# Two-bank last tile and an earlier, coarser x0 store in a recommendation tower

### What does this kernel compute?

```python
def rec(x0, W0, W1, W2):            # x0: 512 x 32 fields x 16, fp32
    xk, outs = x0, []
    for W in (W0, W1, W2):          # W0: 32x32x64, W1, W2: 32x64x64
        xk = relu(einsum('bmd,bhd,mhk->bkd', x0, xk, W))
        outs.append(sum(xk, axis=2))
    return concatenate(outs, axis=1)            # 512 x 192

e = stack([tbl_f[ids[:, f]] for f in range(32)], axis=1)
h = concatenate([rec(e, W0, W1, W2), dense_ctx], axis=1)   # 512 x 208
h = maximum(h @ W_top1 + b_top1, 0)             # 208 x 512
h = maximum(h @ W_top2 + b_top2, 0)             # 512 x 256
y = h @ W_top3                                  # 256 x 1
```

### What was edited?

The last tile's layer-2 sum is made as two sums, one for each pair, the second into a buffer of its own; top layer 1 takes both with the same weights. Its blocks lie in two banks (`m_ps`, and the bank of `y_ps` that the job before last has left), and blocks 2 and 3 are begun in front of the last unit of the last job. ScalarE makes the relus of one bank, VectorE those of the other, and layer 2 takes them in the order 0, 2, 1, 3; layer 2's two blocks go the same way, in `t_ps` and `x_ps`. `keep_warm(1)` goes. For tiles 1 to 3, x0 is transposed by eight matmuls with strided columns so that each partition holds 2 KB that are adjacent in `x0_dram`, and stored by four DMAs with runs of 2 KB instead of three with runs of 512 B. Tile 2 is transposed in front of unit 1 and tile 3 in front of unit 3, both formerly unit 5.

```diff
@@ -67,7 +67,7 @@
 GATHERS = {(1, 0): 11, (2, 0): 3, (1, 1): 11, (2, 1): 2, (1, 2): 11, (2, 2): 3, (1, 3): 10, (2, 3): 3, (1, 4): 10}
 assert sum(GATHERS.values()) == 2 * FIELDS
 
-TRANSPOSE_AT, DENSE_AT, MLP3_AT = 5, 4, 1
+TRANSPOSE_AT, DENSE_AT, MLP3_AT = {2: 1, 3: 3}, 4, 1
 
 
 
@@ -233,6 +233,12 @@
         x_ps = ctx.enter_context(nc.psum_tensor("x_ps", [P, 2, PC], F32))
         t_ps = ctx.enter_context(nc.psum_tensor("t_ps", [P, 4, P], F32))
         m_ps = ctx.enter_context(nc.psum_tensor("m_ps", [P, 4, P], F32))
+
+        LAST_BANK = JOBS[2, PAIRS - 2].bank
+        last1_ps = (m_ps, y_ps[:, LAST_BANK, :].rearrange("p (q b) -> p q b", b=P))
+
+        last_zin = emb[:, 0, 0:P]
+        last2_ps = (t_ps[:, 0, :], x_ps[:, 0, 0:P])
         ids_ps = x_ps.rearrange("p s c -> p (s c)")
 
         def turn_ps(n, half):
@@ -276,6 +282,10 @@
         h1_ready = sem("h1_ready")
         h2_mm = sem("h2_mm")
         h2_ready = sem("h2_ready")
+        last1_mm = sem("last1_mm")
+        last1_ready = [sem(f"last1_ready{n}") for n in range(2)]
+        last2_mm = sem("last2_mm")
+        last2_ready = [sem(f"last2_ready{n}") for n in range(2)]
         y_mm = sem("y_mm")
         y_copied = sem("y_copied")
         y_stored = sem("y_stored")
@@ -290,7 +300,7 @@
         w_loaded = [sem(f"w_loaded{n}") for n in range(2)]
         wt_loaded = sem("wt_loaded")
 
-        STORES = 3
+        FIRST_STORES, STORES = 3, 4
         block = ctx.enter_context(nc.Block())
 
         @block.sync
@@ -339,12 +349,12 @@
             sp.dma_start(dctx[:, :, :], dense_ctx.rearrange("(t p) n -> p t n", p=P)).then_inc(dctx_loaded, 16)
             load_weights(0)
 
-            sp.wait_ge(x0_stored, 16 * STORES)
+            sp.wait_ge(x0_stored, 16 * FIRST_STORES)
             for c in FIRST_LOADS:
                 load_tile(0, c // UNIT, c % UNIT, first_loaded if c == 0 else unit_loaded[slot_of(0, c // UNIT)])
             for p in range(1, PAIRS):
                 if p % 2 == 0:
-                    sp.wait_ge(x0_stored, 16 * STORES * (p // 2 + 1))
+                    sp.wait_ge(x0_stored, 16 * (FIRST_STORES + STORES * (p // 2)))
                 sp.wait_ge(z_made, JOBS[0, p - 1].units[-1].index + 1)
                 load_left(p)
                 for n, u in enumerate(LOAD_ORDER):
@@ -455,6 +465,24 @@
                     n += 1
                     for job in hooks.get(n, ()):
                         sums(*job)
+
+            def last_sum(part, p):
+
+                dve.wait_ge(xs_ready, JOBS[2, p].number + 1)
+                dve.wait_ge(h1_mm, TILES - 1)
+                dve.tensor_reduce(out=last_zin if part else zin[:, 2, :], in_=xs[:, ODD if part else 2, :].rearrange("p (d b) -> p b d", b=P),
+                                  op=ALU.add, axis=AX.X).then_inc(zin_ready, 1)
+
+            def last_top1():
+                dve.wait_ge(last1_mm, 2)
+                for m in range(2):
+                    dve.tensor_scalar(out=h1[:, 2 + m, :], in0=last1_ps[1][:, m, :], scalar1=bt1[:, 2 + m:3 + m], scalar2=0.0,
+                                      op0=ALU.add, op1=ALU.max).then_inc(last1_ready[1], 1)
+
+            def last_top2():
+                dve.wait_ge(last2_mm, 2)
+                dve.tensor_scalar(out=h2[:, 1, :], in0=last2_ps[1], scalar1=bt2[:, 1:2], scalar2=0.0,
+                                  op0=ALU.add, op1=ALU.max).then_inc(last2_ready[1], 1)
 
             def sums(layer, p):
 
@@ -509,8 +537,11 @@
             layer_units(2, p, 0, LATE, hooks={2: [(1, p)]})
             layer_units(1, p + 1, hooks={2: [(0, p + 1)]})
             layer_units(2, p, LATE, UNITS)
-            layer_units(2, p + 1, hooks={1: [(1, p + 1)], 2: [(2, p)]})
-            sums(2, p + 1)
+            layer_units(2, p + 1, hooks={1: [(1, p + 1)]})
+            last_sum(0, p)
+            last_sum(1, p + 1)
+            last_top1()
+            last_top2()
 
         @block.scalar
         def _(act):
@@ -539,15 +570,22 @@
 
             def store_x0(tile):
                 act.wait_ge(x0t_ready, tile + 1)
-                base = tile * X0ROWS * ROW
+                base, rest = tile * X0ROWS * ROW, X0ROWS - 2 * FIELDS
+                if tile == 0:
+                    for row in (0, FIELDS):
+                        act.dma_start(bass.AP(x0_dram, base + row * ROW, [[P, P], [8 * ROW, 4], [1, P]]), x0t[:, :, :]).then_inc(x0_stored, 16)
+                    act.dma_start(bass.AP(x0_dram, base + 2 * FIELDS * ROW, [[P, rest * DIM], [1, P]]), x0t[0:rest * DIM, 0, :]).then_inc(x0_stored, 16)
+                    return
                 for row in (0, FIELDS):
-                    act.dma_start(bass.AP(x0_dram, base + row * ROW, [[P, P], [8 * ROW, 4], [1, P]]), x0t[:, :, :]).then_inc(x0_stored, 16)
-                rest = X0ROWS - 2 * FIELDS
-                act.dma_start(bass.AP(x0_dram, base + 2 * FIELDS * ROW, [[P, rest * DIM], [1, P]]), x0t[0:rest * DIM, 0, :]).then_inc(x0_stored, 16)
+                    act.dma_start(bass.AP(x0_dram, base + row * ROW, [[CH, 2], [PC, 2 * FIELDS], [1, CH]]),
+                                  x0t.rearrange("p q b -> p (q b)")).then_inc(x0_stored, 16)
+                for up in range(2):
+                    act.dma_start(bass.AP(x0_dram, base + 2 * FIELDS * ROW + up * CH, [[PC, 2 * rest], [1, CH]]),
+                                  x0t[HID * up:HID * up + 2 * rest, :, :].rearrange("p q b -> p (q b)")).then_inc(x0_stored, 16)
 
             def copy_x0(tile):
                 act.wait_ge(x0_transposed, tile + 1)
-                act.wait_ge(x0_stored, 16 * STORES * tile)
+                act.wait_ge(x0_stored, 16 * (FIRST_STORES + STORES * (tile - 1)))
                 act.activation(x0t[:, :, :], t_ps[:, :, :], ACT.Copy).then_inc(x0t_ready, 1)
 
             def top1(n):
@@ -568,7 +606,7 @@
                 act.wait_ge(y_mm, n)
                 if n > 1:
                     act.wait_ge(y_stored, 16 * (n - 1))
-                act.activation(yrow[:, :], m_ps[0:1, 0, :], ACT.Copy).then_inc(y_copied, 1)
+                act.activation(yrow[:, :], m_ps[0:1, 3 if n == TILES else 0, :], ACT.Copy).then_inc(y_copied, 1)
                 act.wait_ge(y_copied, n)
                 act.dma_start(out[P * (n - 1):P * n, :].rearrange("b o -> o b"), yrow[:, :]).then_inc(y_stored, 16)
 
@@ -602,6 +640,15 @@
                 for half in range(2):
                     op = act.activation(dst[:, CH * half:CH * (half + 1)], turn_ps(n, half), ACT.Copy)
                 op.then_inc(turned, 1)
+
+            def last_top1():
+                act.wait_ge(last1_mm, 1)
+                for m in range(2):
+                    act.activation(h1[:, m, :], last1_ps[0][:, m, :], ACT.Relu, bias=bt1[:, m:m + 1]).then_inc(last1_ready[0], 1)
+
+            def last_top2():
+                act.wait_ge(last2_mm, 1)
+                act.activation(h2[:, 0, :], last2_ps[0], ACT.Relu, bias=bt2[:, 0:1]).then_inc(last2_ready[0], 1)
 
             copy_weights(0)
             copy_weights(1)
@@ -647,8 +694,8 @@
             top2(t)
             top3(t)
             evac(2, p + 1)
-            top1(TILES)
-            top2(TILES)
+            last_top1()
+            last_top2()
             top3(TILES)
 
         @block.tensor
@@ -684,6 +731,14 @@
                     pe.wait_ge(turned, len(TURNS))
                 pe.wait_ge(gathered[tile % 2], 16 * (len(COLD) if tile == 0 else FIELDS * (tile // 2 + 1) - (FIELDS - len(COLD)) * (tile % 2 == 0)))
                 pe.wait_ge(x0t_ready, tile)
+                if tile > 0:
+
+                    for n in range(DIM // 2):
+                        d = 4 * (n % 2) + n // 2
+                        op = pe.matmul(t_ps[HID * (d // 4):HID * (d // 4 + 1), d % 4, :], emb[:, tile % 2, d:FIELDS * DIM:DIM // 2], ident[:, :],
+                                       start=True, stop=True)
+                    op.then_inc(x0_transposed, 1)
+                    return
                 for q in range(4):
                     op = pe.transpose(t_ps[:, q, :], emb[:, tile % 2, P * q:P * (q + 1)], ident[:, :])
                 op.then_inc(x0_transposed, 1)
@@ -709,21 +764,37 @@
                                       unit is j.units[-1] and k == len(unit.tiles) - 1)
                     op.then_inc(contracted, 1)
 
-            def mlp1_begin(n):
-                pe.wait_ge(y_copied, n - 1)
-                pe.wait_ge(zin_ready, 3 * n - 1)
-                pe.wait_ge(dense_ready, n)
+            def last_mlp1_begin(half):
+                pe.wait_ge(y_copied, TILES - 1)
+                pe.wait_ge(zin_ready, 3 * TILES)
+                pe.wait_ge(dense_ready, TILES)
+                for m in (2 * half, 2 * half + 1):
+                    cols, to = slice(P * m, P * (m + 1)), last1_ps[m // 2][:, m % 2, :]
+                    pe.matmul(to, wt1d[:, cols], dense_t[:, :], start=m % 2 == 0, stop=False, skip_group_check=True)
+                    for lay in range(3):
```

(45 more changed lines are left out.)

### What did one profiled run look like?

The page is one execution under the profiler, slowest core; times in us unless marked ns, Lnnn a source line. Parts: engine busy times, 40 slices in busy tenths (PEclk is TensorE's granted clock), DMA queues, the critical chain, the costliest instruction groups (busy, mean ns, idle before and its releaser), DMA issues.

```text
span 373.5 us, 4537 instructions
## 1 busy us (share of the span) xinstructions
PE 337.8 (90%) x1774; PEld 142.9 (38%) x1774; DVE 298.7 (80%) x169; ACT 106.6 (29%) x207; POOL 293.5 (79%) x159
## 2 busy tenths in 40 slices
PE   5776878998997699999997899999998999998996
PEld 5666622332321133533341234433422344332445
DVE  6961159889985999899959999899689988995810
ACT  0002224247005500561037002630291016405102
POOL 5777787779988999889988998898366954699740
PEclk9896999999999999999999999999999999999999
DMA  6796999999799999999799999997999999900000
GB/s 151 180 275 172 216 256 251 250 214 278 204 246 248 248 256 259 252 246 239 185 243 241 249 251 260 260 261 194 246 248 247 249 250 251 252 26 1 0 2 0
DMA packets 42009, 78.03 MB, mean 209 GB/s; under 512 B 16227, under 2 KB 24688, under 8 KB 41922
## 3 DMA queue, kind: packets, MB, share of 16 engines
q1 hardware_dynamic: 23962, 71.44, 77.6%
q10 hardware_dynamic: 14346, 5.36, 5.8%
q0 software_dynamic: 3680, 0.95, 2.2%
HBM read 75.56 MB, written 5.35 MB: 217 GB/s over the span
## 4 chain that ended last, share of the span: by engine, by line
PE 53%; POOL 19%; issue 8%; DMA 8%; DVE 7%; ACT 3%; SPq 1%; ACTq 0%; DVEq 0%
PE y_ps L658 43%; POOL emb L374 10%; POOL pz L397 9%; DMA ring<-x_dram 6%; DVE z L451 4%; PE m_ps L745 2%; PE m_ps L736 2%; ACT x_ps L521 2%; DMA emb<-in_tbl,idx 1%; DVE z L424 1%; ACT xdup L527 1%; DVE z L447 1%; PE x_ps L678 1%; PE m_ps L737 1%; PE t_ps L688 1%
## 5 line engine op out<-in xcount | busy, mean ns | idle before, releaser
L451 DVE TENSOR_TENSOR z<-x_ps,ring 128x2048 f32<-128x2048 f32 x83 | 184.2, 2280 | 4.2 <-PE y_ps L658 3.5
L397 POOL TENSOR_TENSOR pz<-xdup,ring 128x2048 f32<-128x2048 f32 x36 | 163.2, 4567 | 29.0 <-ACT xdup L527 21.3
L658 PE MATMUL y_ps<-z,wl 128*64 128x512 f32 x736 | 168.9, 595 | 12.1 <-DVE z L451 6.0
L374 POOL DMA_INDIRECT emb<-in_tbl,idx x115 | 129.4, 1125 | 36.5 <-issue 34.1
L658 PEld LDWEIGHTS y_ps<-z,wl 128*64 128x64 f32 x736 | 51.0, 137 | 115.9 <-issue 99.9
L424 DVE TENSOR_TENSOR z<-left,ring 128x2048 f32<-128x2048 f32 (+1 forms) x24 | 49.5, 2080 | 32.6 <-DMA ring<-x_dram 16.8
L658 PE MATMUL y_ps<-pz,wl 128*64 128x512 f32 x288 | 68.2, 594 | 1.8 <-POOL pz L397 1.7
L521 ACT ACTIVATE x_ps<-y_ps 64x512 f32<-64x512 f32 x64 | 36.5, 570 | 90.8 <-PE y_ps L658 90.0
L658 PE MATMUL y_ps<-z,w0s 128*64 128x512 f32 x160 | 36.9, 598 | 6.6 <-DVE z L424 6.6
L658 PEld LDWEIGHTS y_ps<-pz,wl 128*64 128x64 f32 x288 | 20.1, 137 | 44.4 <-issue 34.5
L527 ACT ACTIVATE xdup<-y_ps 64x512 f32<-64x512 f32 x60 | 35.5, 591 | 0.9
(11 more groups left out here) (59 smaller groups left out, 122.6 us busy)
## 6 DMA issues: line engine op xcount, KB each, us to landing
ring<-x_dram SPq DMA_DIRECT2D x122, 512.0 KB, 16.5
left<-x_dram SPq DMA_DIRECT2D x7, 512.0 KB, 13.2
x_dram<-x0t ACTq DMA_DIRECT2D x8, 256.0 KB, 3.3
emb<-in_tbl,idx POOLq DMA_INDIRECT x115, 7.6
w_h<-in_L_rec_W ACTq DMA_DIRECT2D x2, 512.0 KB, 12.5
wl<-w_h SPq DMA_DIRECT2D x4, 256.0 KB
wt<-in_W_top SPq DMA_DIRECT2D x2, 384.0 KB, 6.6
w_h<-in_L_rec_W ACTq DMA_DIRECT2D x2, 336.0 KB, 15.3
```

The costliest lines, as they stand in the source:

```text
L374: pool.indirect_dma_start(out=emb[:, tile % 2, DIM * t:DIM * (t + 1)], out_offset=None, in_=tables[t], in_offset=bass.IndirectOffsetOnAxis ...
L397: pool.tensor_tensor(out=pz[:, unit.index % PZR, :, :], in0=xdup[:, source.spread, None, :].broadcast_to([P, UNIT, PC]), in1=ring[:, slot, ...
L451: op = dve.tensor_tensor(out=z[:, unit.index % ZR, :, :], in0=x_ps[:, source.spread, None, :].broadcast_to([P, UNIT, PC]), in1=ring[:, slo ...
L658: op = pe.matmul(y_ps[HID * c:HID * (c + 1), bank, :], weights, products[:, CH * c:CH * (c + 1)], start=start, stop=stop)
```

### What were the times without the change?

| what | value |
|---|---|
| profiled execution | 375.35 us, its span 373.5 us |
| TensorE (PE) busy | 337.8 us, 90% |
| VectorE (DVE) busy | 298.7 us, 80% |
| GpSimd (POOL) busy | 293.5 us, 79% |
| ScalarE (ACT) busy | 106.6 us, 29% |
| share of the chain of waits | PE 53%, POOL 19%, DVE 7%, ACT 3% |
| mean rate moved, slices 26 to 29 of 40 (from 0) | 261, 194, 246, 248 GB/s |
| the same, slices 18 to 20 | 239, 185, 243 GB/s |
| gather `emb<-in_tbl`, issue to landing, median | 7.6 us |
| store `x_dram<-x0t` (L544), median | 3.3 us |
| top layer 1, one block of 128 outputs, `mlp1` | 1.28 us (starts 231.80 and 233.08) |
| the same in `mlp1_begin`, without layer 2's sum | 1.05 us (starts 361.94 and 362.99) |

### Faster or slower?

Run time went up by 9.3%.

The kernel after takes 411.0 us (median of 4 runs, 407.33 to 412.78) against 375.67 us: 1.0935 times the time before, 95% interval 1.0854 to 1.1016. Forecast were 374.0 us, 371.6 to 375.8. The profiled execution took 412.78 us, with a span of 411.0 us.

A forecast was written before the change was run, and what follows sets the result against it. TensorE was taken to set the pace, with VectorE and the DMA engines close behind. From 375.8 us, -1.3 for the tail and -0.4 for the tile switches gave 374.1 us; predicted 374.0 us, range 371.6 to 375.8.

The forecast's parts named there:

- the transposes: Tiles 1 to 3: eight fp32 matmuls, near 2 us instead of 0.66 us, +1.3 us of TensorE in each tile.
- the places: Tile switches: transposing about 7 us sooner recovers perhaps 2.5 us at tile 2; net -1.2 us there, 0 for tile 3.
- the tail: After the last job: relu chain loses 1.1 and 0.4 us, blocks begun ahead cost 0.3 us; net gain about 1.3 us.
- the slow side: Whole kernel: 376.9 us if transposes and tile 3's gather stall cost in full and later TensorE waits are VectorE's; slower 0.11.
- the +0.8 us for tile 1: Tile 1's switch: net term of +0.8 us in the forecast sum.
- a stall on the last gather: Tile 3: gather lands near 247 us, new transpose place comes at about 245.5 us, so TensorE may stand 1.5 us.

### Why was the prediction wrong?

**The main cause.** The kernel got 35 us slower because the two 256 KB stores of each of tiles 1 to 3 were carried by two of the 16 DMA engines. Their pattern in DRAM begins with a dimension of 2. While such a store ran alone the DMA share was 0.13 and the rate 51 GB/s, where the loads run at about 250 GB/s; from a store's issue to the first load that waits for it, it took 14 us instead of 4.3 to 5.1 us at tiles 2 and 3 (27.2 instead of 24.2 us at tile 1, where older loads were in front). With each store cut in two, so that every pattern begins with a dimension of 64, and everything else of the change kept, the kernel took 372.96 us, 0.986 of the kernel before. With the new stores and their transposes alone put into the kernel before, it took 414.63 us. Neither the transposes, the 2 KB runs nor the places can be the cause, since the fast kernel has them all.

"DMA: Bandwidth & Descriptors" of the Trainium skill, section "Why a DMA increments its semaphore by 16 and not by 1", says that a DMA uses the largest number of engines up to 16 that divides the slowest dimension on both sides. The trace agrees: by that rule it is two engines for dimensions of 2 and 128, which would be a DMA share of 0.125 where 0.13 was measured, and 16 for 64 and 64, where 0.85 was measured with such a store alone in flight.

**The step that failed.** The prediction took the new stores as no dearer than the old ones: it priced the transposes, the places and the tail, and gave the store itself no term at all. It gave no reason for leaving it out, and the order of the dimensions in the diff, a 2 in front, is not weighed anywhere in it. By the two ratios, 1.0935 with the stores as they are and 0.9858 with them spread, the term was worth about 0.108 of the time before, some 40 us, where all the forecast's other terms sum to -1.7 us. The sentence on how the time might end on the slow side named other things, 376.9 us at most, and the range ended at 375.8 us. (Two small slips beside it: the parts of the tail, 1.1 + 0.4 - 0.3, make 1.2 us and not 1.3, and no working stands behind the +0.8 us for tile 1.)

**How 10 us of delay at a store becomes 13 of lost time.** That is the case at tiles 2 and 3; tile 1 is told under ScalarE's stall. Three links were seen. First, loads for the new tile are issued only when the store has landed, and VectorE's layer-0 products wait for them (5.54 and 3.05 us at the switch to tile 2). Second, these delayed products fall together with GpSimd's products of the next layer; while those ran, a product of 1.23 us took 10.13 us and TensorE waited 8.45 us. When GpSimd was made to wait for them, the kernel went from 411 to 400.64 us, so this link is worth about 10 us of the 35; the two ratios, 1.0935 and 1.0645, have intervals of 0.8 to 0.9 percentage points each way. Third, after the long waits the granted clock stood at 0.5 instead of 1.0 for a while (1.2 for 2.4 GHz; 0.50 from 304 to 308 us, after waits of 1.79 and 5.86 us): over the same 736 and 160 matmuls the busy time rose from 168.9 to 173.7 us and from 36.9 to 41.4 us, 9.3 us in all, tile 1 included. With GpSimd held back the same two groups still took 173.5 and 40.2 us, so this loss stands nearly apart from the second link.

"SBUF — State Buffer" of the Trainium skill, section "SBUF: two separate sides", states that VectorE and GpSimd share a port pair that one of them holds for a whole instruction, and names VectorE operations with two SBUF inputs among those that need it. The trace agrees: both inputs of this product lie in SBUF, and VectorE's products with one input in PSUM ran beside GpSimd's at 2.28 us each. In the records VectorE's product begins 0.09 us ahead of GpSimd's and stands still all the same, through two GpSimd products in a row; starts on GpSimd are rough, so who had the ports first isn't shown.

**ScalarE's stall.** At tile 1 ScalarE stood for 14.65 us in the issue of two 8 KB stores behind the two long ones, and TensorE waited 14.23 us. This is where the 11.4 us lost at tile 1 went in the changed kernel, for its first load came only 4.0 us later than before. Taking the stall away didn't win them back: with the small stores issued first it was gone and the kernel took 416.63 us. The idle time came back some 35 us later, behind the late loads, as waits of 4.18 and 1.13 us and a VectorE product that ran into GpSimd's for 10.35 us. So in these runs the stall was not a loss on top of the late landing; what it would cost without that collision was not tried. A run with the stores on SyncE (409.74 us) says the same less clearly, since it also began the store of tile 1 some 10 us later.

**The transposes.** They were forecast as near 2 us for 16 records instead of 0.66 us, +1.3 us for each tile. They took 1.13 to 1.24 us, about +0.5 us: the estimate used the rate of matmuls with 128-column weights, these load 64 columns.

**The sooner places.** The prediction counted on 2.5 us at tile 2, since the transposes came 7 us sooner. With the stores spread, the transposes did come 6.8 us sooner than before (165.36 us), yet the tile's first load was issued at 178.76 us as against 178.60 us before, and the same waits of 1.28 and 1.85 us stood at the switch. Part of the lead goes because ScalarE copies only after other relus, at 169.13 us; the store then takes 9.0 us from its first issue to the first load, where 5.1 us were taken before. When it was issued, at 169.76 us, the DMA engines were still full with earlier loads: their busy share was 1.05 from 168 to 170 us, 1.01 to 172 us and 0.91 to 174 us. The same kernel with tiles 2 and 3 transposed in front of unit 5 again issued its store at 175.08 us and its first load 4.7 us later, at 179.81 us, so that some 8 us of lead at the transposes were 1.1 us at the first load; its waits at the switch were 1.28 and 1.85 us once more. The step that failed here is that a sooner transpose makes a sooner load. For tile 3 a stall on the last gather was named; none was seen.

**The tail.** The direction was right and the size was not. From TensorE's first work behind unit 6 of the last job to the end of the span it took 13.4 us before (360.12 to 373.5) and 12.7 us after (398.30 to 411.0), with nothing of the disturbance in between: -0.7 us, not -1.3 us. The chain after, 384 to 411 us:

```profile
398.36 0.41 PE y_ps L773 x2
398.78 0.86 PE y_ps L775 x6
...
400.92 1.87 PE y_ps L705 x8
...
405.79 0.45 PE y_ps L780 x4
406.24 0.01 issue
406.25 0.49 PE t_ps L789 x2
...
408.12 0.38 ACT h L651
```

The relus between the top layers are off the chain (0.01 us of issue where 1.15 us of relus stood), layer 2 takes 1.84 us for 2.06 us, and from its end to the start of the third it takes 0.45 us for 0.70 us. Against this the blocks begun ahead cost 5.1 us instead of 4.2 us, and all of that 0.9 us is on TensorE's path. The prediction hid two thirds of it behind GpSimd's last product; that product ended at 397.92 us, before TensorE came to the blocks at 398.30 us.

**What stays open.** With the stores spread the kernel is 1.4% faster than before (interval 0.8 to 2.1%), some 5 us, of which the tail explains 0.7 us. What gives the rest is open. At tile 1 its first load came at 93.57 us instead of 101.53 us, but TensorE's later marks hardly moved (second top layer of tile 1 at 192.5 us for 192.2 us). The same kernel with the places as before gave 0.992 (0.976 to 1.008) and does not tell what the places give. Open too is why two engines moved 51 GB/s, a fifth of the 250 GB/s of the loads and not an eighth.

### What carries over to other kernels?

Before pricing a DMA by its bytes and run length, read the outermost dimension of its pattern on both sides: a pattern of `[[512, 2], [1024, 64], [1, 512]]` moved 2 KB runs at 51 GB/s, and the same bytes as two patterns of 64 rows left no slice under 187 GB/s at these switches. The sign in this profile was a DMA share near 2/16 with data still to move. A delay in a tightly interleaved kernel also shifts which instructions run side by side, so it can cost more than its own length: look for operations whose duration, not only their start, has changed.

### What did the runs show of the hardware?

- A layer-0 product on VectorE (two SBUF inputs) stood still through two GpSimd products in a row: 10.13 us and 10.35 us for an operation of 1.23 us, and 1.23 us again once GpSimd was held back.
- Issuing an 8 KB store behind two 256 KB stores of 0.13 DMA share held ScalarE for up to 14.28 us; ahead of them it took 0.32 us at most. Issued last, the large stores took 0.6 us each at most. Why the third issue blocks was not tried.
- Eight fp32 matmuls with 64 strided weight columns take 1.13 us as 16 records, 0.07 us each, where four transposes took 0.66 us.
